# A four-layer graph network: the mask copy into a third score bank on ScalarE, the copy of the values on VectorE, and another order of calls

**Trace summary.** The page is one execution under the profiler, slowest core; times in us unless marked ns, Lnnn a source line. Parts: engine busy times, 40 slices in busy tenths (PEclk is TensorE's granted clock), DMA queues, the critical chain, the costliest instruction groups (busy, mean ns, idle before and its releaser), DMA issues.

```text
span 220.9 us, 6445 instructions; the slowest of 8 cores (220.0 to 220.9 us)
## 1 busy us (share of the span) xinstructions
PE 212.7 (96%) x2319; PEld 183.0 (83%) x2319; DVE 179.2 (81%) x495; ACT 196.2 (89%) x748; POOL 146.0 (66%) x161
## 2 busy tenths in 40 slices
PE   7888999999999999999999999999999999999994
PEld 3676888979898989988998999898998988798751
DVE  1361797899987779787988799887999988988995
ACT  4289999999999999899999999999999989995363
POOL 3047778465958585669578685879586746888741
PEclk9999999999999999999999999999999999999999
DMA  7991340101100201010101000100001000002012
GB/s 168 280 300 52 83 109 3 49 3 49 25 27 3 47 9 43 4 47 3 47 3 49 3 3 1 50 0 4 0 3 47 1 3 0 4 0 98 0 53 95
DMA packets 5072, 9.80 MB, mean 44 GB/s; under 512 B 560, under 2 KB 944, under 8 KB 5040
## 3 DMA queue, kind: packets, MB, share of 16 engines
q1 hardware_dynamic: 5040, 9.38, 14.7%
HBM read 7.28 MB, written 2.10 MB: 42 GB/s over the span
## 4 chain that ended last, share of the span: by engine, by line
PE 58%; ACT 27%; DVE 7%; issue 3%; DMA 3%; POOL 1%; SPq 1%; DVEq 0%
ACT probs L831 13%; PE ring L412 13%; PE ring L490 10%; PE ring L465 8%; PE ring L428 7%; PE scores L455 6%; ACT pT L845 5%; PE ring L478 5%; PE ring L552 3%; DMA stage_A<-in_w_A 3%; PE scores L441 2%; ACT scores L841 1%; ACT v L820 1%; ACT oT_hi L853 1%; DVE x_in_D L1183 1%
## 5 line engine op out<-in xcount | busy, mean ns | idle before, releaser
L1500 POOL TENSOR_TENSOR probs<-probs,inv_denom 128x512 f32<-128x512 f32 x64 | 66.7, 1056 | 42.2 <-DVE inv_denom L1130 42.2
L831 ACT ACTIVATE probs<-scores,neg_max 128x128 f32<-128x128 f32 x256 | 89.1, 494 | 0.7 <-DVE neg_max L1125 0.6
L831 ACT ACTIVATION_READ_ACCUMULATOR probs<-scores,neg_max 128x1 f32 x256 | 71.4, 304 | 0.0
L1125 DVE TENSOR_REDUCE neg_max<-scores 128x4 f32<-128x512 f32 x64 | 39.9, 684 | 5.0 <-PE scores L455 4.9
L845 ACT COPY pT<-ring 128x512 f32<-128x512 f32 x64 | 37.9, 681 | 3.9 <-PE ring L465 3.8
L465 PE MATMUL ring<-ident,probs 128*128 128x128 f32 x256 | 35.4, 276 | 1.5 <-POOL probs L1500 1.5
L465 PEld LDWEIGHTS ring<-ident,probs 128*128 128x128 f32 x256 | 28.7, 141 | 6.1 <-issue 1.8
L455 PE MATMUL scores<-kT,qT 32*128 32x128 f32 x512 | 20.9, 286 | 0.1
L455 PEld LDWEIGHTS scores<-kT,qT 32*128 32x128 f32 x512 | 17.7, 186 | 3.9 <-issue 2.9
L478 PE MATMUL ring<-pT,v 128*32 128x128 f32 x512 | 18.9, 278 | 0.1
L1464 POOL TENSOR_TENSOR xT_lo<-x_turned,xT_hi 128x512 fp32r<-128x512 f32 x8 | 10.2, 1273 | 12.0 <-ACT xT_hi L792 12.0
(11 more groups left out here) (167 smaller groups left out, 587.7 us busy)
## 6 DMA issues: line engine op xcount, KB each, us to landing
x_turned<-in_x_turned SPq DMA_DIRECT2D x8, 256.0 KB, 3.9
x_in_A<-in_x SPq DMA_DIRECT2D x8, 256.0 KB, 3.7
out<-result SPq DMA_DIRECT2D x7, 256.0 KB, 2.1
stage_A<-in_w_A SPq DMA_DIRECT2D x4, 256.0 KB, 5.8
stage_B<-in_w_B SPq DMA_DIRECT2D x2, 512.0 KB, 8.8
later_rows<-in_later_rows SPq DMA_DIRECT2D x1, 388.0 KB, 10.2
first_rows<-in_first_rows SPq DMA_DIRECT2D x1, 256.0 KB, 6.8
stage_conv<-in_w_conv SPq DMA_DIRECT2D x1, 256.0 KB, 10.1
```

Source lines behind the costliest of these rows:

```text
L831: last = nc.scalar.activation(probs[s][:, b, h, :], scores[g][:, slot * P:(slot + 1) * P], ACT.Exp, bias=neg_max[s][:, g, slot:slot + 1], ...
L1125: nc.vector.tensor_reduce(neg_max[u % 2][:, g, :], scores[g][:].rearrange("p (n k) -> p n k", k=P), AX_X, ALU.max, negate=True).then_inc(m ...
L1500: tt(probs_, probs_, by, ALU.mult).then_inc(probs_ready[b * FC + c], 1)
```

**Old kernel.**

| | us |
|---|---|
| median of 3 runs | 223.0 |
| the profiled execution, its own time | 222.66 |
| its span (slowest core; the cores lie between 220.0 and 220.9) | 220.9 |
| TensorE busy | 212.7 (96%) |
| ScalarE busy | 196.2 (89%) |
| VectorE busy | 179.2 (81%) |
| GpSimd busy | 146.0 (66%) |

**Computes.**

```python
q, k, v = split(x @ w_qkv)                      # layer A; layer B has biases
attn = einsum('bhnd,bhmd->bhnm', q, k) * scale
attn = where(mask == 0, -inf, attn)             # B: attn + (1 - adj) * -1e9
attn = softmax(attn, axis=-1)
o = einsum('bhnm,bhmd->bhnd', attn, v) @ w_out + b
x = layernorm(x + o + ln(o))                    # B: layernorm(x + o)
x = layernorm(x + norm_adj @ (x @ weight) + bias)               # layer C
x = layernorm(x + max(relu(A[:, :, None, :] + (C - A)[:, :, :, None]), -1))  # layer D: A = adj @ x, C = A + b
```

**Change tried.**

`SEEDED` goes from banks 2 and 3 to banks 1, 2 and 3: from unit 1 on, ScalarE copies the mask into three banks and TensorE writes it into bank 0 alone. `save_v`, the copy of the values from PSUM, goes from ScalarE to VectorE. The order of calls is new on TensorE, ScalarE, VectorE and GpSimd, in prologue, step and tail. The order within each step, and TensorE's last calls:

```diff
--- before.py
+++ after.py
-SEEDED = range(2, 4)
+SEEDED = range(1, 4)
...
@@ TensorE: the step of the steady state @@
     def step(u):
+        if is_unit(u - 2, "A"): output(u - 2)
+        if is_unit(u, "A"): project(u, 1, "k")
+        if is_unit(u - 5, "B"): pool_product(u - 5)
+        if is_unit(u - 2, "B"): values(u - 2)
+        if is_unit(u, "B"): project(u, 1, "k")
+        if is_unit(u, "B"): project(u, 0, "q")
+        if is_unit(u - 2, "B"): output(u - 2)
+        if is_unit(u - 1, "B"): probs_transpose(u - 1, 1)
+        if is_unit(u, "A"): score_mask(u)
         if is_unit(u, "B"): project_v(u)
+        if is_unit(u - 1, "B"): probs_transpose(u - 1, 0)
+        if is_unit(u + 1, "B"): transpose_input(u + 1)
+        if is_unit(u - 1, "A"): probs_transpose(u - 1, 0)
+        if is_unit(u - 1, "B"): probs_transpose(u - 1, 3)
+        if is_unit(u - 1, "A"): probs_transpose(u - 1, 1)
         if is_unit(u, "B"): score_mask(u)
-        if is_unit(u - 5, "B"): pool_product(u - 5)
-        if is_unit(u + 1, "B"): transpose_input(u + 1)
-        if is_unit(u - 1, "B"): probs_transpose(u - 1, 1)
-        if is_unit(u - 1, "A"): probs_transpose(u - 1, 0)
+        if is_unit(u, "A"): score(u, 0)
+        if is_unit(u, "A"): score(u, 2)
         if is_unit(u - 1, "A"): probs_transpose(u - 1, 2)
-        if is_unit(u - 1, "A"): probs_transpose(u - 1, 1)
+        if is_unit(u, "A"): score(u, 1)
         if is_unit(u, "B"): score(u, 0)
-        if is_unit(u, "A"): score_mask(u)
+        if is_unit(u, "B"): score(u, 2)
         if is_unit(u, "B"): score(u, 1)
-        if is_unit(u - 1, "B"): probs_transpose(u - 1, 0)
-        if is_unit(u, "A"): score(u, 0)
-        if is_unit(u, "B"): score(u, 2)
         if is_unit(u, "B"): score(u, 3)
         if is_unit(u - 1, "A"): probs_transpose(u - 1, 3)
-        if is_unit(u, "A"): score(u, 1)
-        if is_unit(u, "A"): score(u, 2)
+        if is_unit(u - 1, "A"): values(u - 1)
         if is_unit(u, "A"): score(u, 3)
-        if is_unit(u - 1, "A"): values(u - 1)
+        if is_unit(u - 2, "B"): mix(u - 2)
         if is_unit(u - 1, "B"): probs_transpose(u - 1, 2)
-        if is_unit(u - 2, "B"): mix(u - 2)
-        if is_unit(u - 1, "B"): probs_transpose(u - 1, 3)
+        if is_unit(u + 1, "A"): project(u + 1, 0, "q")
+        if is_unit(u - 3, "B"): convolve(u - 3)
         if is_unit(u, "A"): project_v(u)
-        if is_unit(u - 3, "B"): convolve(u - 3)
-        if is_unit(u + 1, "A"): project(u + 1, 0, "q")
-        if is_unit(u - 1, "B"): values(u - 1)
-        if is_unit(u - 1, "A"): output(u - 1)
-        if is_unit(u + 1, "B"): project(u + 1, 0, "q")
-        if is_unit(u + 1, "B"): project(u + 1, 1, "k")
-        if is_unit(u - 1, "B"): output(u - 1)
-        if is_unit(u + 1, "A"): project(u + 1, 1, "k")
 
...
@@ TensorE: the last calls @@
     output(last_unit, 1)
     mix(last_unit)
     convolve(last_unit)
-    keep_warm(1)
+    pool_product(last_unit - 1)
     mix(last_unit, 1)
-    pool_product(last_unit - 1)
     convolve(last_unit, 1)
-    keep_warm(1)
+    keep_warm(2)
     pool_product(last_unit)
-    keep_warm(2)
-    keep_warm(2)
-    pool_product(last_unit, 1)
     keep_warm(2)
     keep_warm(5)
     keep_warm(1)
+    pool_product(last_unit, 1)
...
@@ ScalarE @@
-    def save_v(u):
-        act.wait_ge(*filled("v", u))
-        nc.scalar.copy(flat(v[u % 2]), bank("v", u)[:]).then_inc(emptied_sem("v", u), 1)
...
@@ ScalarE: the step of the steady state @@
     def step(u):
-        if is_unit(u - 2, "B"): heads_hi(u - 2)
-        if is_unit(u - 1, "B"): exps(u - 1, 0, 2)
-        if is_unit(u - 2, "A"): heads_hi(u - 2)
-        if is_unit(u - 6, "B"): pool_rectify(u - 6)
+        if u == 3: split_weights(BLOCKS_A + 3, BLOCKS_A + 4)
+        if is_unit(u - 1, "B"): exps(u - 1, 0, 3)
+        if is_unit(u - 1, "B"): exps(u - 1, 0, 0)
+        if is_unit(u - 3, "B"): mix_hi(u - 3)
         if is_unit(u - 1, "A"): exps(u - 1, 1, 3)
-        if is_unit(u - 1, "B"): exps(u - 1, 0, 3)
         if is_unit(u - 1, "A"): exps(u - 1, 1, 0)
         if is_unit(u - 1, "A"): exps(u - 1, 1, 1)
-        if is_unit(u - 1, "B"): exps(u - 1, 0, 0)
+        if is_unit(u, "A"): save_q(u)
         if is_unit(u - 1, "A"): exps(u - 1, 1, 2)
-        if is_unit(u - 3, "B"): mix_hi(u - 3)
-        if is_unit(u, "A"): save_q(u)
+        if is_unit(u - 1, "B"): exps(u - 1, 1, 1)
+        if is_unit(u - 1, "B"): exps(u - 1, 1, 3)
+        if is_unit(u - 1, "B"): exps(u - 1, 1, 0)
+        if is_unit(u, "B"): save_k(u)
+        if is_unit(u - 1, "B"): exps(u - 1, 1, 2)
         if is_unit(u, "B"): save_q(u)
-        if is_unit(u - 1, "B"): exps(u - 1, 1, 1)
-        if is_unit(u, "B"): save_k(u)
-        if is_unit(u - 1, "B"): exps(u - 1, 1, 3)
+        if is_unit(u, "B"): seed_scores(u, 1)
+        if is_unit(u, "A"): save_k(u)
+        if is_unit(u, "A"): seed_scores(u, 1)
+        if is_unit(u, "A"): seed_scores(u, 2)
+        if is_unit(u, "B"): seed_scores(u, 3)
+        if is_unit(u, "A"): seed_scores(u, 3)
+        if is_unit(u + 1, "B"): input_hi(u + 1)
+        if is_unit(u - 1, "B"): save_probs(u - 1, 1)
         if is_unit(u, "B"): seed_scores(u, 2)
-        if is_unit(u - 1, "B"): exps(u - 1, 1, 0)
-        if is_unit(u - 1, "B"): exps(u - 1, 1, 2)
-        if is_unit(u, "A"): save_k(u)
-        if is_unit(u, "B"): save_v(u)
-        if is_unit(u, "A"): seed_scores(u, 2)
-        if is_unit(u, "A"): seed_scores(u, 3)
-        if is_unit(u, "B"): seed_scores(u, 3)
-        if is_unit(u + 1, "B"): input_hi(u + 1)
-        if u == 4: split_weights(BLOCKS_B, BLOCKS_B + 1)
-        if is_unit(u - 1, "B"): save_probs(u - 1, 1)
         if is_unit(u - 1, "A"): save_probs(u - 1, 0)
         if is_unit(u - 1, "B"): save_probs(u - 1, 0)
+        if is_unit(u - 1, "B"): save_probs(u - 1, 3)
+        if is_unit(u - 1, "A"): save_probs(u - 1, 1)
+        if u == 4: split_weights(BLOCKS_B, BLOCKS_B + 1)
+        if is_unit(u - 1, "A"): save_probs(u - 1, 2)
+        if is_unit(u + 1, "A"): input_hi(u + 1)
         if is_unit(u - 1, "B"): save_probs(u - 1, 2)
-        if u == 3: split_weights(BLOCKS_A + 3, BLOCKS_A + 4)
-        if is_unit(u - 1, "B"): save_probs(u - 1, 3)
+        if is_unit(u - 4, "B"): save_pool_hi(u - 4)
         if is_unit(u, "A"): exps(u, 0, 3)
-        if is_unit(u - 1, "A"): save_probs(u - 1, 2)
-        if is_unit(u - 1, "A"): save_probs(u - 1, 1)
-        if is_unit(u + 1, "A"): input_hi(u + 1)
-        if is_unit(u - 4, "B"): save_pool_hi(u - 4)
         if is_unit(u, "A"): exps(u, 0, 2)
-        if is_unit(u, "A"): save_v(u)
         if is_unit(u - 1, "A"): save_probs(u - 1, 3)
         if is_unit(u, "A"): exps(u, 0, 1)
         if is_unit(u, "A"): exps(u, 0, 0)
         if is_unit(u, "B"): exps(u, 0, 1)
+        if is_unit(u, "B"): exps(u, 0, 2)
+        if is_unit(u - 1, "B"): heads_hi(u - 1)
+        if is_unit(u - 5, "B"): pool_rectify(u - 5)
+        if is_unit(u - 1, "A"): heads_hi(u - 1)
 
...
@@ VectorE @@
+    def save_v(u):
+        dve.wait_ge(*filled("v", u))
+        nc.vector.tensor_copy(flat(v[u % 2]), bank("v", u)[:]).then_inc(emptied_sem("v", u), 1)
...
@@ VectorE: the step of the steady state @@
     def step(u):
-        if is_unit(u - 1, "A"): invert(u - 1, 1)
-        if is_unit(u - 3, "B"): mix_lo(u - 3)
-        if is_unit(u - 2, "A"): project_done(u - 2)
         if is_unit(u - 2, "B"): add_resid("B", "proj", u - 2)
         if is_unit(u - 1, "B"): invert(u - 1, 1)
+        if is_unit(u - 5, "B"): pool_terms(u - 5)
+        if is_unit(u - 2, "A"): statistics("I", u - 2)
+        if is_unit(u - 2, "B"): statistics("B", u - 2)
         if u == 4: split_weights(BLOCKS_A + 3, BLOCKS_A + 4)
-        if is_unit(u - 2, "A"): statistics("I", u - 2)
-        if is_unit(u - 5, "B"): pool_terms(u - 5)
-        if is_unit(u - 2, "B"): statistics("B", u - 2)
-        if is_unit(u - 6, "B"): normalise_d(u - 6)
+        if is_unit(u, "B"): save_v(u)
+        if is_unit(u + 1, "B"): input_lo(u + 1)
+        if is_unit(u, "A"): row_max(u, 0)
         if is_unit(u - 4, "B"): normalise_c(u - 4)
-        if is_unit(u + 1, "B"): input_lo(u + 1)
+        if is_unit(u, "A"): row_max(u, 3)
+        if is_unit(u, "A"): row_max(u, 2)
+        if is_unit(u - 6, "B"): pool_centre(u - 6)
         if is_unit(u - 2, "B"): normalise_b(u - 2)
-        if is_unit(u, "A"): row_max(u, 3)
-        if is_unit(u, "A"): row_max(u, 0)
-        if is_unit(u, "A"): row_max(u, 2)
         if is_unit(u, "A"): row_max(u, 1)
         if is_unit(u - 2, "A"): norm_inside(u - 2)
         if is_unit(u - 3, "B"): add_resid("C", "conv", u - 3)
         if is_unit(u, "B"): row_max(u, 1)
         if is_unit(u, "B"): row_max(u, 2)
+        if is_unit(u, "B"): row_max(u, 3)
         if is_unit(u, "B"): row_max(u, 0)
-        if is_unit(u, "B"): row_max(u, 3)
         if is_unit(u, "A"): invert(u, 0)
+        if is_unit(u, "A"): save_v(u)
+        if is_unit(u - 1, "B"): heads_lo(u - 1)
```

(144 more changed lines are left out.)

159 lines of the change are left out of this document (67 added, 92 removed).

**Forecast.** TensorE was taken to bound about 80 to 177 us, ScalarE 44 to 68. TensorE's 1.7 to 3.2 us less, up to 1 us back from ScalarE and an unknown order part gave about 2.3 us less: 220.7 us, range 217.0 to 225.5.

**Outcome.** Slower: a run takes 1.5% more time than it did.

The kernel after the change takes 225.68 us (median; 224.82 to 227.35) against 222.84 us (222.50 at the least) for the kernel before on the same chip: 1.0147 times as long, interval 1.0123 to 1.0172. By that ratio it is slower by 3.3 us of 222.84 (2.8 us between the medians), where 2.3 us less was forecast. The ratio compares the means of the undisturbed executions; one of the kernel before, at 245.55 us, is left out, since the cores of one die got a lower clock in it.

What follows compares the result with a forecast made beforehand.

Steps and rivals of the forecast that it cites:

- A mask product costs 0.215 us, 15 of them 3.2 us of TensorE's work: TensorE, units 1 to 15: one mask product fewer per unit, 0.215 us each, 3.2 us of work.
- 1.7 to 3.2 us of that comes off the time: Whole kernel: 1.7 us from about 8 units where TensorE is the limit, up to 3.2 us from all 15.
- ScalarE's exchange costs it up to 1 us: Early, ScalarE-bound units: value copy of 0.661 us swapped for mask copy of 0.758 us, about 1 us lost at most.
- VectorE at 22.7 us per pair fits: Pair of units: the values' copies raise VectorE from 21.31 to 22.7 us, still under 23.6 us.
- The rival of 228 us by late inverse sums: Over 11 steps: late VectorE delays exponentials and transposes half a microsecond per unit, near 228 us; slower by over 2%: 0.15.
- The tail's filling products cancel a wait there, so nothing is counted: Tail: more filling products ahead of the last pool product about equal the present wait; counted as nothing.
- The new order's share is unknown and may close waits in the prologue: Order of calls: an unknown part, left unsized, which may also close waits in the prologue.

Runs made afterwards that it cites:

- two hand-made orders: Changed kernel with prologue gaps closed, unit 14's layers put ahead in the tail: 1.0360; same with inverse sums before unit 14's norm, two warming products out: 1.0216.

**Why the prediction missed.**

The main cause: in the new prologue TensorE has nothing to do for 1.7 to 1.8 us of some 2 us at 31 to 36 us, and on some of the eight cores (one to four, and not the same ones in every execution) its clock is then halved to 0.50 for 3 to 4 us. One such fall costs 1.5 us, and the kernel's time is that of its slowest core. The idle time alone cost nothing there: six cores that had it and kept their clock took 35.97 to 36.09 us for units 1 to 3, against 36.08 to 36.20 with it closed (and eight dummy products in its place). With these idle stretches closed, by two products put back in their old places and eight dummy products, the kernel goes from 1.0147 to 1.0063 times the time before, and the slowest core of the profiled execution from 225.2 to 222.1 us (in three further ones of the changed kernel it was 222.9 to 223.8). That is 0.84% of the 1.47%, 1.9 us; a transfer that lands late on some cores and for which the new prologue waits has a share in it that no run took apart. A shorter gap did less: 0.9 to 1.1 us, made in the kernel before by moving the product for unit 1's values forward, cost 0.4% and never the clock.

The second part, 0.63% or 1.4 us, is on every core and not from the clock. Cut at the last inverse sums (VectorE's reciprocals of the softmax sums) of units 0, 3, 13 and 15, it is +0.2 us in units 1 to 3, −0.6 us in the ten units of the steady state, −0.4 us in the two after them, and +2.0 us behind the last one (23.7 against 21.6 us), 1.2 us in sum. The new order comes to the last inverse sums sooner and has work of unit 14 left for later: its output product starts at 196.7 instead of 193.1 us. Of the 2.0 us some 1.7 go with the order of the tail, since kernels with the exchange and the old tail take 21.9 to 22.0 us there. Which of the calls in the tail costs it stays open: four warming products out changed 0.2 us of 224, within the intervals; two hand-made orders gave 1.036 and 1.022; and the whole old tail shortened the last stretch to 22.0 us and lengthened the one before it by 2.8 us.

The prediction's steps:

- *A mask product costs 0.215 us, 15 of them 3.2 us of TensorE's work.* Held: on five cores with all records and an unbroken clock busy time went down by 2.7 to 3.9 us. (That the page's 212.7 and 209.5 us give just 3.2 is luck: the second is of a core at half clock for 7 us and with 15 records missing.)
- *1.7 to 3.2 us of that comes off the time.* Missed: it was 1.0 us to the end of unit 15 (0.6 + 0.4). The 24 us window of a pair showed TensorE at 24.00 and ScalarE at 23.10, and the step took this as one limit. But in windows of 12 us of the same trace ScalarE is full as well in one half (12.00 of 12) and TensorE alone in the other (12.00 against 11.10). After the change the chain that ended last runs through ScalarE for some 7 us of each pair (142.5 to 149.8 us, say), where it had been TensorE's throughout. Time freed on TensorE ahead of such a stretch is lost in it; that this is why 1.0 us came and not more is read from the chain, no run tested it.
- *ScalarE's exchange costs it up to 1 us.* It cost less than that: ScalarE's busy time is 196.2 us in both kernels. The copies of layer B's mask took 0.666 us on average, not 0.758, those of layer A's 0.724 as before (0.725), against the 0.661 us of the value copies given up.
- *VectorE at 22.7 us per pair fits.* Held: it is at 22.2 us, and its copy takes 0.665 us. The rival of 228 us by late inverse sums did not come about. With the same exchange in the old order of calls it did, and worse: 239.6 us, ten units in 130.0 us instead of 119.5. So the new order was needed, and the prediction, which could not tell what it was for, gave it no term.
- *The tail's filling products cancel a wait there, so nothing is counted.* Held for these products: the last pool product, which had waited 1.01 us before the change, now starts right behind them, within 0.2 us of its input. As the tail's whole term it missed, by 2.0 us: the rest of the tail's order had also changed and was put at nothing.
- *The new order's share is unknown and may close waits in the prologue.* This is the step that failed most. It was left unsized, with a friendly sign; it opened waits there, and with them falls of the clock, worth 1.9 us. Which calls were pulled forward stood in the order of the prologue (`fold_bias`, the product that folds a bias in, before the values product of unit 0, and the projection of unit 1's values before unit 1's transposes), and what TensorE would then have left to do at 34 us could have been asked.

So the sum was right on the costs of single instructions and wrong in three places where the order decides: the prologue, the steady state and the tail. The range's upper end of 225.5 us was missed by only 0.2 us, but the forecast had the change as a gain, and by other mechanisms.

**What to carry to other kernels.**

When a diff moves calls on an engine that bounds the kernel, list for the prologue and the tail what is left behind the moved call to cover the next wait; work pulled forward there can be a gap later, and where the slowest core sets the time, one halved clock on one core is the whole kernel's loss. Look for the limit in windows as short as the stages, since a mean over a pair of stages hides that two engines are full in one of them. Before believing one long gap on one core, compare the others: a missing record of a product can make one gap out of two. And price a faster steady state together with its tail: the start of the last unit may come sooner only because work has been left for after it.

**What the runs showed of the hardware.**

- The same program with the same idle time does not get the same clock on all cores. Behind a wait of 1.30 us at 25 us, present on all eight cores when only the projection of unit 1's values was put back, the clock fell to 0.50 on core 6 and not on the seven others. In the changed kernel, behind 1.7 to 1.8 us of idle time on all eight, it fell on cores 0 and 4 and stayed 1.00 on the rest. Behind 0.9 to 1.1 us it fell on no core in four executions. What tells the cores apart no run here shows.
- A fall of the clock to 0.50 in the prologue lasts 3 to 4 us in these traces and makes its core 1.5 to 1.6 us late (37.5 against 36.0 us in units 1 to 3 of the changed kernel, 37.7 against 36.1 to 36.2 with the projection of unit 1's values put back).
- A norm's operation on VectorE (128x256 from SBUF to SBUF) took 0.40 to 0.41 us as a rule. With unit 14's layers put ahead and the inverse sums before their norm, two in a row took 1.35 us beside a GpSimd addition of 128x512 and 1.13 us beside a GpSimd scaling of 128x512. On core 5 of the kernel before, of the changed one and of that run, all 14 such operations of more than 0.45 us began while a GpSimd operation of 128x512 ran (an addition or a scaling) and ended 0.15 us behind its end; beside GpSimd operations of 128x2 none was lengthened. The Trainium skill, "SBUF — State Buffer", section "SBUF: two separate sides", has the port pair of these two engines as an exclusive lock that one of them holds for a whole instruction. By that rule VectorE waits until the GpSimd operation is done; the ends at 0.15 us behind it agree, though no run here took the GpSimd operations away.
